# A power in two parts, statistics on another engine, and a Gelu in halves, in a four-layer kernel on one core

**Trace summary.** One profiled execution on the slowest core, in us unless ns is written; L12 is line 12 of the kernel. 1 busy time (PEld: TensorE's weight loads), 2 busy tenths in 40 slices (PEclk: granted clock), 3 DMA queues, 4 the chain that ended last, 5 costly groups with the idle time before them and its releaser, 6 DMA issues.

```text
span 211.0 us, 3571 instructions
## 1 busy us (share of the span) xinstructions
PE 166.1 (79%) x1144; PEld 134.1 (64%) x1144; DVE 138.4 (66%) x371; ACT 107.7 (51%) x301; POOL 88.2 (42%) x139
## 2 busy tenths in 40 slices
PE   0394961895799999999893866749988999979883
PEld 0393840433577777776792655648986988959872
DVE  1985999755488765542236499968999987881100
ACT  3957228594455445546212233245856964565641
POOL 3992234800000000000067886788476765465430
PEclk9999698569999999999997599988999999999999
DMA  6409940030001111100201111010000000000000
GB/s 209 146 5 303 387 153 2 3 100 0 3 0 31 33 34 31 31 24 11 62 26 25 40 37 28 12 25 16 0 0 3 13 13 3 14 3 16 13 17 21
DMA packets 9315, 9.98 MB, mean 47 GB/s; under 512 B 1608, under 2 KB 6223, under 8 KB 9297
## 3 DMA queue, kind: packets, MB, share of 16 engines
q1 hardware_dynamic: 8784, 8.71, 12.8%
q0 software_dynamic: 512, 1.05, 1.9%
HBM read 7.90 MB, written 1.84 MB: 46 GB/s over the span
## 4 chain that ended last, share of the span: by engine, by line
PE 44%; DVE 28%; POOL 9%; issue 8%; ACT 6%; DMA 4%; SPq 0%; DVEq 0%; POOLq 0%; ACTq 0%
PE ps_mix L1149 8%; PE ps_logit L1170 4%; PE ps_turn L1170 4%; POOL rstd L411 4%; PE ps_work L1041 3%; PE ps_work L1042 3%; PE ps_mix L1200 3%; PE ps_work L1043 3%; DVE bwd L961 3%; DVE mixed L781 3%; DVE fwd L961 2%; PE ps_mix L1086 2%; DVE src L995 2%; POOL wd L426 2%; DVE x L938 2%
## 5 line engine op out<-in xcount | busy, mean ns | idle before, releaser
L426 POOL DMA_INDIRECT wd<-y_rows,index x16 | 19.2, 1203 | 68.1 <-DMA y_rows<-y_sb 64.2
L411 POOL TENSOR_TENSOR rstd<-ve,minus_half 128x1 f32<-128x1 f32 (+1 forms) x28 | 23.7, 847 | 10.5 <-DVE ve L1001 5.1
L1084 PE MATMUL ps_mix<-ident,fwd 128*128 128x128 f32 x16 | 5.8, 364 | 13.7 <-DVE bwd L765 10.6
L1149 PE MATMUL ps_mix<-onehot,xh 128*128 128x320 f16 (+1 forms) x64 | 16.1, 286 | 0.5 <-DVE onehot L868 0.5
L1149 PE MATMUL ps_mix<-onehot,xl 128*128 128x320 f16 (+1 forms) x64 | 15.9, 286 | 0.0
L620 ACT ACTIVATE hid<-ps_work,col 128x320 f32<-128x320 f32 x32 | 14.2, 532 | 2.8 <-PE ps_work L1043 2.8
L868 DVE TENSOR_SCALAR onehot<-iota_s,slot 128x320 f16<-128x320 f16 (+1 forms) x64 | 13.7, 286 | 0.0
L399 POOL TENSOR_SCALAR ve<-ssq 128x1 f32<-128x1 f32 (+1 forms) x17 | 8.4, 496 | 11.5 <-ACT yfb L543 11.3
L1257 PE MATMUL ps_rank<-u_sb,even 128*128 128x128 f32 x64 | 12.6, 279 | 0.0
L1253 PE MATMUL ps_rank<-xT,w1u 128*128 128x128 f32 x64 | 12.5, 276 | 0.0
L1084 PEld LDWEIGHTS ps_mix<-ident,fwd 128*128 128x128 f32 x16 | 3.1, 193 | 14.4 <-DVE bwd L765 11.0
(11 more groups left out here) (222 smaller groups left out, 511.9 us busy)
## 6 DMA issues: line engine op xcount, KB each, us to landing
w_stage<-w_up SPq DMA_DIRECT2D x9, 256.0 KB, 5.3
wd<-w_down SPq DMA_DIRECT2D x9, 256.0 KB, 5.6
y_rows<-y_sb SPq DMA_DIRECT2D x8, 128.0 KB, 1.8
ctxT_sb<-ctxT SPq DMA_DIRECT2D x1, 512.0 KB, 3.6
x<-x_in SPq DMA_DIRECT2D x1, 512.0 KB, 4.1
w1d<-l_down SPq DMA_DIRECT2D x2, 256.0 KB
even<-xn SPq DMA_DIRECT2D x32, 0.5 KB
out<-x SPq DMA_DIRECT2D x8, 64.0 KB, 1.6
```

Of the source, the lines that this page charges most:

```text
L411: nc.gpsimd.tensor_tensor(rstd[:, i, a:b], ve[:, i, a:b], minus_half[:, 0:b - a], ALU.pow).then_inc(root_step if shifted else rstd_ok[i], 1)
L426: nc.gpsimd.indirect_dma_start(out=y_got[:, i, t, :], out_offset=None, in_=y_rows[:, :], in_offset=bass.IndirectOffsetOnAxis(ap=index[:, i ...
L1149: last = mm(ps_mix[k][:, 0:SEEN[t]], part[:, t, :], onehot[:, e % 2, t, 0:SEEN[t]], start=(n == 0), stop=(n == NB - 1))
```

**Timings so far.**

| | us |
|---|---|
| time, median of 3 runs (lowest to highest) | 213.97 (212.88 to 214.51) |
| the profiled execution's own time | 212.75 |
| its span | 211.0 |
| TensorE matmul busy | 166.1 (79%) |
| VectorE busy | 138.4 (66%) |
| ScalarE busy | 107.7 (51%) |
| GpSimd busy | 88.2 (42%) |

**Task.**

```python
def _birwkv(r, k, v, w, u):                # block 1; r = layernorm(x), k = v = ctx
    ew, ek, cur = exp(w), exp(k), exp(u + k)
    # A, B: decayed running sums of ek*v and ek, forward (f) and backward (b)
    wkv = (Af + Ab + cur * v) / (Bf + Bb + cur)
    return sigmoid(r) * wkv

def _L0_ffn_ref(x, ...):                   # block 2; 8 experts, top 2, 320 slots each
    probs = softmax(x @ Wr)                # the choice of two experts for each token
    y_fb = gelu(x @ fw1 + fb1) @ fw2 + fb2 # the fallback, for tokens past the slots
    ...                                    # per expert: gelu(x[idx] @ W1 + b1) @ W2 + b2

def _L1_xattn_ref(query, key, value, ...): # block 3; attention between the 16 heads of one token
    energy = einsum('nhld,ngld->nlhg', q, k)
    out = einsum('nlhg,ngld->nhld', softmax(energy / sqrt(dm)), v)
    return layernorm(out) * ln_g + ln_b @ Wo.T + bo      # layernorm first, then the product

def _L1_ffn_ref(x, ...):                   # block 4; m1, m2 are built from 16 rows of x
    h = gelu(x @ W1.T + scale * x @ m1.T + b1)           # 512 columns
    return h @ W2.T + scale * h @ m2.T + b2
```

**Modification.** The power of the first layernorm is taken for four tiles at a time (root0 has two parts), and er waits for its own half. The statistics of groups 0 to 2 before block 2 are taken on ScalarE; group 3's stay on VectorE. Every variance that ScalarE sums up after the first block is now scaled there too (a small Identity into ve), where GpSimd did it (spread). Block 4's 512 hidden columns lie in two PSUM banks in place of one, and its up products, Gelu and down products are each done in two halves. All eight lists of steps are rebuilt. The diff, without the tail lists of the engines other than ScalarE and the changed counts of semaphores:

```diff
--- before.py
+++ after.py
 PE_HEAD = in_order("""
-    mix:0 mix:1 prep kv:0 mix:2 kv:1 kv:2 kv:3 mix:3 turn:0 turn:1 logits:0 turn:2 logits:1 fbup:0:0 turn:3 logits:2
-    fbup:0:1 logits:3 fbup:0:2 fbup:0:3 fbup:1:0 rank:0 fbup:1:1 fbup:1:2 fbup:1:3 gather:0 rank:1 rank:2 up:0
+    mix:0 mix:1 kv:0 kv:1 mix:2 kv:2 kv:3 prep mix:3 turn:0 turn:1 fbup:0:0 fbup:0:1 logits:0 fbup:0:2 logits:1
+    turn:2 fbup:0:3 logits:2 turn:3 logits:3 fbup:1:0 fbup:1:1 rank:0 fbup:1:2 rank:1 fbup:1:3 gather:0 rank:2 up:0
     gather:1 rank:3 down:0 up:1 back:0 gather:2 rank:4 down:1 up:2 back:1 gather:3 rank:5 down:2 up:3 back:2
     gather:4 rank:6 down:3 up:4 back:3 gather:5 rank:7 down:4 up:5 back:4 gather:6 down:5 up:6 back:5 gather:7
     down:6 up:7 back:6 down:7 back:7
 """)
 DVE_HEAD = in_order("""
-    ekv:0 scan:0 ekv:1 scan:1 ekv:2 scan:2 mixer:0 mixer:1 ekv:3 mixer:2 scan:3 stat1:0 stat1:1 stat1:2 mixer:3
-    xlow:0 xlow:1 stat1:3 wrlow split:0 xlow:2 pick:0 split:8 xlow:3 pick:1 pick:2 pick:3 choose elig:0 rank:0
-    elig:1 onehot:0 rank:1 elig:2 onehot:1 low:0 rank:2 elig:3 split:1 low:1 rank:3 elig:4 onehot:2 split:2 yout:0
-    onehot:3 low:2 rank:4 elig:5 onehot:4 split:3 yout:1 low:3 rank:5 elig:6 onehot:5 split:4 yout:2 low:4 rank:6
-    elig:7 onehot:6 split:5 yout:3 low:5 rank:7 onehot:7 split:6 yout:4 low:6 slots split:7 yout:5 low:7 yout:6
-    yout:7 weights
+    ekv:0 scan:0 ekv:1 scan:1 ekv:2 scan:2 mixer:0 mixer:1 ekv:3 scan:3 mixer:2 xlow:0 xlow:1 mixer:3 split:8
+    stat1:3 wrlow split:0 pick:0 xlow:2 pick:1 xlow:3 pick:2 pick:3 choose elig:0 rank:0 elig:1 onehot:0 rank:1
+    elig:2 onehot:1 low:0 rank:2 elig:3 split:1 low:1 rank:3 elig:4 onehot:2 split:2 yout:0 onehot:3 low:2 rank:4
+    elig:5 onehot:4 split:3 yout:1 low:3 rank:5 elig:6 onehot:5 split:4 yout:2 low:4 rank:6 elig:7 onehot:6 split:5
+    yout:3 low:5 rank:7 onehot:7 split:6 yout:4 low:6 slots split:7 yout:5 low:7 yout:6 yout:7 weights
 """)
 ACT_HEAD = in_order("""
-    ek:0 ek:1 ek:2 stat0:0 stat0:1 stat0:2 stat0:3 ek:3 wr split:8 er:0 er:1 er:2 er:3 split:0 prep kv:0 kv:1 kv:2
-    kv:3 norm1:0 norm1:1 norm1:2 rows:0 rows:1 norm1:3 rows:2 rows:3 fbup:0:0 fbup:0:1 fbup:0:2 fbup:0:3 fbup:1:0
-    fbup:1:1 fbup:1:2 fbup:1:3 high:0 split:1 up:0 split:2 high:1 down:0 up:1 split:3 high:2 down:1 up:2 split:4
-    high:3 down:2 up:3 split:5 high:4 down:3 up:4 split:6 high:5 down:4 up:5 split:7 high:6 down:5 up:6 high:7
-    down:6 up:7 gap down:7
+    ek:0 ek:1 ek:2 stat0:0 stat0:1 stat0:2 stat0:3 er:0 ek:3 er:1 wr split:8 split:0 er:2 er:3 kv:0 kv:1 stat1:0
+    stat1:1 norm1:0 prep norm1:1 kv:2 kv:3 rows:0 stat1:2 rows:1 fbup:0:0 norm1:2 norm1:3 rows:2 fbup:0:1 rows:3
+    fbup:0:2 fbup:0:3 fbup:1:0 fbup:1:1 fbup:1:2 fbup:1:3 high:0 split:1 up:0 split:2 high:1 down:0 up:1 split:3
+    high:2 down:1 up:2 split:4 high:3 down:2 up:3 split:5 high:4 down:3 up:4 split:6 high:5 down:4 up:5 split:7
+    high:6 down:5 up:6 high:7 down:6 up:7 gap down:7
 """)
 POOL_HEAD = in_order("""
-    bias rows fold root0 x1:0 x1:1 x1:2 root1:0 root1:1 root1:2 x1:3 root1:3 masks
+    bias root0:0 rows root0:1 fold x1:0 x1:1 root1:0 root1:1 x1:2 x1:3 root1:2 root1:3 masks
...
 ACT_TAIL = in_order("""
     fbdown:0 fbdown:1 fbdown:2 stat3:0 turn3:0 fbdown:3 stat3:1 turn3:1 ecopy:0 exp:0 stat3:2 ecopy:1 turn3:2 exp:1
-    stat3:3 vcopy:0 square:0 turn3:3 ecopy:2 stat5:0 norm5:0 vcopy:1 turn5:0 exp:2 stat3:4 square:1 ecopy:3 lora:0
-    turn3:4 up1:0 exp:3 stat5:1 lowT:0 vcopy:2 low:0 norm5:1 stat3:5 ecopy:4 turn5:1 turn3:5 square:2 lora:1 exp:4
-    stat5:2 up1:1 norm5:2 vcopy:3 stat3:6 lowT:1 square:3 ecopy:5 turn5:2 turn3:6 low:1 lora:2 exp:5 stat5:3 up1:2
-    norm5:3 vcopy:4 stat3:7 turn5:3 turn3:7 lowT:2 square:4 ecopy:6 lora:3 low:2 up1:3 stat5:4 exp:6 norm5:4 vcopy:5
-    lowT:3 ecopy:7 square:5 turn5:4 low:3 lora:4 exp:7 stat5:5 up1:4 norm5:5 vcopy:6 lowT:4 turn5:5 square:6 low:4
-    lora:5 stat5:6 up1:5 norm5:6 vcopy:7 lowT:5 turn5:6 square:7 low:5 lora:6 stat5:7 up1:6 norm5:7 lowT:6 turn5:7
-    low:6 lora:7 up1:7 lowT:7 low:7
+    vcopy:0 square:0 ecopy:2 stat5:0 stat3:3 exp:2 turn3:3 vcopy:1 norm5:0 stat3:4 square:1 stat3:5 turn3:4 turn5:0
+    lora:0 up1:0:0 ecopy:3 stat5:1 up1:0:1 norm5:1 vcopy:2 exp:3 square:2 stat3:6 lowT:0 turn5:1 ecopy:4 turn3:5
+    low:0 lora:1 stat3:7 stat5:2 exp:4 up1:1:0 vcopy:3 up1:1:1 norm5:2 turn3:6 lowT:1 square:3 turn5:2 low:1 ecopy:5
+    lora:2 turn3:7 exp:5 stat5:3 up1:2:0 vcopy:4 up1:2:1 norm5:3 square:4 lowT:2 turn5:3 ecopy:6 lora:3 low:2
+    up1:3:0 up1:3:1 exp:6 stat5:4 vcopy:5 lowT:3 norm5:4 square:5 ecopy:7 turn5:4 low:3 lora:4 exp:7 stat5:5 up1:4:0
+    vcopy:6 norm5:5 up1:4:1 square:6 turn5:5 lowT:4 lora:5 low:4 stat5:6 up1:5:0 norm5:6 up1:5:1 vcopy:7 turn5:6
+    square:7 lowT:5 lora:6 low:5 stat5:7 up1:6:0 up1:6:1 norm5:7 lowT:6 turn5:7 low:6 lora:7 up1:7:0 up1:7:1 lowT:7
+    low:7
 """)
...
+        eps_col = sb("eps_col", [P, 2])
...
+        H1 = (ps_h1[:, 0:2 * P], ps_low[:, 2 * P:4 * P])
...
-            def root(i, a, b, count, shifted=False):
+            def root(i, a, b, count, shifted=False, ready=None):
 
                 nonlocal roots
-                if count is not None:
-                    pool.wait_ge(ve_ok[i], count)
+                pool.wait_ge(ready or ve_ok[i], count)
                 nc.gpsimd.tensor_tensor(rstd[:, i, a:b], ve[:, i, a:b], minus_half[:, 0:b - a],
                                         ALU.pow).then_inc(root_step if shifted else rstd_ok[i], 1)
...
                                             ALU.mult, ALU.add).then_inc(fold_ok, 1)
                 elif name == "root0":
 
-                    spread(0, 0, NB, NB)
-                    nc.gpsimd.tensor_tensor(rstd[:, 0, :], ve[:, 0, :], minus_half[:, :], ALU.pow).then_inc(rstd_ok[0], 1)
-                    pool.wait_ge(rstd_ok[0], 1)
-                    nc.gpsimd.tensor_scalar(neg_rstd[:, :], rstd[:, 0, :], -1.0, None, ALU.mult).then_inc(rstd_ok[0], 1)
-                    pool.wait_ge(rstd_ok[0], 2)
-                    nc.gpsimd.tensor_tensor(mu_rstd[:, :], neg_rstd[:, :], neg_mean[:, 0, :],
+                    h, = a
+                    ts = slice(h * NB // 2, (h + 1) * NB // 2)
+                    spread(0, h * NB // 2, (h + 1) * NB // 2, (h + 1) * NB // 2)
+                    nc.gpsimd.tensor_tensor(rstd[:, 0, ts], ve[:, 0, ts], minus_half[:, 0:NB // 2],
+                                            ALU.pow).then_inc(rstd_ok[0], 1)
+                    pool.wait_ge(rstd_ok[0], 2 * h + 1)
+                    nc.gpsimd.tensor_scalar(neg_rstd[:, ts], rstd[:, 0, ts], -1.0, None, ALU.mult).then_inc(rstd_ok[0], 1)
+                    pool.wait_ge(rstd_ok[0], 2 * h + 2)
+                    nc.gpsimd.tensor_tensor(mu_rstd[:, ts], neg_rstd[:, ts], neg_mean[:, 0, ts],
                                             ALU.mult).then_inc(norm0_ok, 1)
                 elif name == "x1":
                     g, = a
                     xg2 = x[:, g * GT:(g + 1) * GT, :].rearrange("p b d -> p (b d)")
                     nc.gpsimd.tensor_tensor(xg2, xg2, mixed[:, g % 2, :], ALU.add).then_inc(x1_ok, 1)
                 elif name == "root1":
-                    root(1, GT * a[0], GT * a[0] + GT, a[0] + 1, shifted=True)
+                    g, = a
+                    if g < NG - 1:
+                        root(1, GT * g, GT * g + GT, GT * (g + 1), shifted=True)
+                    else:
+                        root(1, GT * g, GT * g + GT, 1, shifted=True, ready=last_ok)
                 elif name == "fetch":
                     fetch(a[0])
                 elif name == "root3":
-                    spread(2, a[0], a[0] + 1, a[0] + 1)
-                    root(2, a[0], a[0] + 1, None)
+                    root(2, a[0], a[0] + 1, a[0] + 1)
                 elif name == "root4":
                     root(3, a[0], a[0] + 1, a[0] + 1)
                 elif name == "root5":
-                    spread(4, a[0], a[0] + 1, a[0] + 1)
-                    root(4, a[0], a[0] + 1, None, shifted=True)
+                    root(4, a[0], a[0] + 1, a[0] + 1, shifted=True)
                 elif name == "xb":
                     t, = a
                     pool.wait_ge(x2_ok, t + 1)
...
             act.wait_ge(ld_ctx, 16)
             moments = 0
 
-            def moment(i, t, source, spare):
+            def moment(i, t, source, spare, spread=True):
 
                 nonlocal moments
                 nc.scalar.activation(spare, source, ACT.Copy, scale=-1.0 / D,
                                      accum_out=neg_mean[:, i, t:t + 1]).then_inc(moment_step, 1)
                 moments += 1
                 act.wait_ge(moment_step, moments)
-                nc.scalar.activation(spare, source, ACT.Square, bias=neg_mean[:, i, t:t + 1],
-                                     accum_out=ssq[:, i, t:t + 1]).then_inc(ssq_ok[i], 1)
+                last = nc.scalar.activation(spare, source, ACT.Square, bias=neg_mean[:, i, t:t + 1],
```

(87 more changed lines are left out.)

**Predicted.** The prediction took the opening to wait on the power before the first mixer and VectorE to pace attention. From 214.0 it took 2.5 us for the opening and 1.5 us for the end, giving 210.0, range 206.0 to 214.0.

**Effect.** The edit saved 3.2% of the run time.

| | before | after |
|---|---|---|
| time, median (lowest to highest), us | 213.53 (212.88 to 214.51) | 206.72 (205.38 to 208.23) |
| the profiled execution's own time | 212.75 | 207.31 |
| its span | 211.0 | 205.5 |
| first query product starts (VectorE) | 113.99 | 111.68 |

The ratio is 0.968 with a 95% interval of 0.960 to 0.976, four runs on each side. The change is worth 6.8 us. The two traces differ by 5.5 us, since the profiled execution of before, at 212.75, was faster than all four timed ones, and that of after, at 207.31, slower than their median.

A forecast was written before the change was run, and what follows sets the result against it.

The forecast's parts named there:

- The first mixer about 3.1 us earlier: Opening: power in halves lets first exponentials run at about 12.6, so the first mixer starts near 15.0, 3.1 us earlier.
- 2.5 us of that reaching the experts: Opening to experts: last mixer begins near 30.0 instead of 32.41, last variance near 34.4 instead of 37.12; counted 2.5 us.
- the expert stage is untouched and shifts as a whole: Expert stage: claimed unchanged, simply moving earlier with the opening, whose gain was counted as 2.5 us.
- Blocks 3 and 4 paced by VectorE: Attention stage: VectorE, 8.21 of 9.00 us busy, sets the pace; Gelu and down halves plus scaling gain 1.5 us at end.
- The scaling off GpSimd worth little: Variance scaling: moving it off GpSimd buys little in attention and saves a hop of 0.3 us at the end.
- The way to the slower side: ScalarE holds back softmax or attention copies 0.5 us on each of eight tiles, giving 216; slower by over 1%: 0.10.

**Why the prediction was right in sign and range, and where it was wrong.**

The forecast was 210.0 us in a range of 206.0 to 214.0; the measured 206.72 is inside, 3.3 us below the forecast and near the range's lower end. The main cause of the outcome is one step's place in TensorE's list: the second expert's rank, two matmuls of 0.17 us, moved from behind the first gather to ahead of the fallback's last up product. They number the tokens that chose the expert, and VectorE's one-hot, the selection matrix that fetches those tokens, is made from the numbers. Moved alone in the kernel before it took the time from 214.09 to 210.12 us, and with it alone put back the changed kernel took 210.29 us, which gives back 3.6 of the 6.8 us. The new blocks 3 and 4, alone, brought 2.5 us.

- The first mixer about 3.1 us earlier, near 15.0, by the power in halves: right. It started at 14.62 for 18.07.
- 2.5 us of that reaching the experts by way of the last mixer (near 30.0) and the last variance (near 34.4): this step failed. They came at 31.92 and 36.74, 0.5 and 0.4 us earlier than before. TensorE was done with the last mix at 30.55, so the estimate for it was close, with the row splitting holding kv back to 18.68. The wait that was missing is on ScalarE. It takes the first statistics only from 23.80, behind its copy of kv at 23.32, and with them ahead of its normalizing it delivers xh, the upper f16 part of the normalized x, at 31.54. VectorE waits for xh (1.06 us) to make the lower part, and has that step ahead of the last mixer. The forecast said that ScalarE had idle time. It had, but in order, and behind a wait. From the last mixer to the variance it took 4.8 us where the forecast had 4.4.
- That the expert stage is untouched and shifts as a whole: wrong where it begins. The forecast read the lists for the mixers and the fallback and not for the ranks. The 3.0 us that the expert stage came earlier is close to the 2.5 forecast by luck: 2.37 of it is the rank's wait, between the first expert's one-hot and the second's, and 0.67 is what the rest of the new opening brought to the first one-hot. The runs add a second part. With the late rank TensorE idles for about 2 us, and in five of six traces its granted clock then fell to about 0.5, at 1.5 to 1.7 us. This would explain why the step alone is worth 3.6 to 4.0 us in the runs, but no record of the timed runs shows the fall.
- Blocks 3 and 4 paced by VectorE, 1.5 us to gain at the end alone: mechanism partly right, size too small. The new blocks 3 and 4 alone brought 2.5 us (211.55 for 214.09). In that kernel's trace 0.9 us lies behind the last value product (18.9 us for 19.8 before), by the Gelu and down products in halves, and 1.6 us in the stage ahead of it (73.6 for 75.3 us), which the forecast had put at nothing. The row it went by has VectorE 8.21 of 9.00 us busy and TensorE 8.60, so it does not show VectorE as the one that sets the pace. The halves alone gave 1.5 us.
- The scaling off GpSimd worth little: right, 213.13 for 213.52 with it alone. The 0.3 us counted for it at the end was an estimate that no row shows by itself.
- The way to the slower side, ScalarE with more small instructions holding back the softmax by 0.5 us in each tile: it did not come with the change. A loss of another kind lies near it. With the new order of blocks 3 and 4 and the products whole, TensorE's order keeps ScalarE waiting 7.37 us for one energy sum, and that kernel took 219.04 for 213.52.

What stays open: how the 2.5 us of blocks 3 and 4 divide beyond 1.5 for the halves and about 0.4 for the scaling, since the order alone is slower and its part exists only with the halves. How the gain of the rest of the opening divides between the split power, the moved statistics and the new order. And how often the clock falls in runs of before, and why it did not in the profiled one, whose rows ahead of the gap look like those of the kernels where it did.

**What to carry to other kernels.**

When a diff rebuilds the lists of in-order engines, find the small steps that another engine waits for, and see whether a large one now stands ahead of them or no longer does: two matmuls of 0.17 us, ready at 47.1 and run at 50.8, cost 2.37 us, where the rest of the reshaped opening brought 0.67. An earlier start is worth only what is left of it where the next stage begins, so follow it to that point on every engine's list, also the one that looks idle. And an order is tuned for the sizes of its steps: the new order of blocks 3 and 4 was part of a gain of 2.5 us with the products in halves, and with them whole it lost about 5 us.

**What the runs showed of the hardware.**

A stretch in which TensorE was busy 0.01 to 0.2 of 2 us, ahead of the first expert, was followed by the lower clock level in five of six traces (0.50 to 0.56 in each trace's lowest window of 2 us), for most of the next four microseconds, and cost 1.5 to 1.7 us each time. In the sixth the clock stayed at 1.00. The expectation for the rank moved alone had priced only its wait, 2.3 us.
